# Twelve weight buffers in place of six, and another order of the loads of the last list of blocks

### What does this kernel compute?

```python
x = x + _L0_attn_ref(_layernorm(x), Wq, Wk, Wv)        # x is (4, 1024, 128) f32
x = x + _L0_ffn_ref(_layernorm(x), w_router, b_router, w1, b1, w2, b2)

def _L0_ffn_ref(x, w_router, b_router, w1, b1, w2, b2):
    B, S, D, E = (4, 256, 128, 8); H = 2 * D
    scores = jax.nn.softmax(x @ w_router + b_router, axis=2)
    expert_probs = jnp.max(scores, axis=2)
    expert_idx = jnp.argmax(scores, axis=2)
    h = jax.nn.relu(jnp.einsum('bsd,edh->ebsh', x, w1) + b1[:, None, None, :])
    y = jnp.einsum('ebsh,ehd->ebsd', h, w2) + b2[:, None, None, :]
    onehot = jax.nn.one_hot(expert_idx, E, dtype=x.dtype)
    return jnp.einsum('ebsd,bse->bsd', y, onehot) * expert_probs[..., None]
```

### Which lines change?

There are twelve weight buffers instead of six, as many as buffers for rows. For the last list SP copies the weights of the first four blocks, with the expert's number worked out from the number of the table's block, as the other lists do; then it waits for the last scattered rows and loads the rows of these four blocks; only then does it load the experts' numbers into registers, and goes on with rows and weights of each block in turn. Before, it loaded the experts' numbers first, copied three blocks' weights, and kept the copies three blocks ahead of the rows.

```diff
-    RING, WRING = 12, 6
+    RING, WRING = 12, 12
...
-            AHEAD = 3
+            AHEAD = 4
             sp.wait_ge(listed, 3)
             last_slots = slots_from(mybir.EngineType.SP, FINAL, BLOCKS - FINAL)
+            for n in range(AHEAD):
+                load_weights(FINAL + n, expert_of(last_slots[n]))
+            sp.wait_ge(rows_out[1], scattered(9))
+            for n in range(AHEAD):
+                load_rows(FINAL + n, last_slots[n])
             sp.wait_ge(experts_listed, 1)
             last_experts = experts_from(mybir.EngineType.SP)
-            for n in range(AHEAD):
+            for n in range(AHEAD, BLOCKS - FINAL):
+                load_rows(FINAL + n, last_slots[n])
                 load_weights(FINAL + n, last_experts[n])
-            sp.wait_ge(rows_out[1], scattered(9))
-            for n in range(BLOCKS - FINAL):
-                load_rows(FINAL + n, last_slots[n])
-                if n + AHEAD < BLOCKS - FINAL:
-                    load_weights(FINAL + n + AHEAD, last_experts[n + AHEAD])
```

### Where does the old version spend its time?

One profiled execution on the slowest core, in us unless ns is written; L12 is line 12 of the kernel. 1 busy time (PEld: TensorE's weight loads), 2 busy tenths in 40 slices (PEclk: granted clock), 3 DMA queues, 4 the chain that ended last, 5 costly groups with the idle time before them and its releaser, 6 DMA issues. The chain is left out here.

```text
span 252.3 us, 4539 instructions
## 1 busy us (share of the span) xinstructions
PE 217.1 (86%) x1190; PEld 159.9 (63%) x1190; DVE 140.7 (56%) x516; ACT 119.1 (47%) x293; POOL 96.7 (38%) x158
## 2 busy tenths in 40 slices
PE   7999899999999999999999999999777085767740
PEld 7975557667667667667667766777666074666630
DVE  3893555665665665745786655456799014324450
ACT  2617265565555555555443644654663043323420
POOL 3703021046046045043053055357767705333470
PEclk9999999999999999999999999999999659757895
DMA  4999999999999999970002673252784535333400
GB/s 122 288 225 183 240 243 204 207 214 197 200 223 201 209 195 209 198 149 23 0 23 86 234 237 117 76 180 79 231 266 137 192 112 162 119 109 97 129 20 0
DMA packets 56264, 39.95 MB, mean 158 GB/s; under 512 B 6045, under 2 KB 51744, under 8 KB 56240
## 3 DMA queue, kind: packets, MB, share of 16 engines
q1 hardware_dynamic: 53968, 35.41, 63.7%
q0 software_dynamic: 2272, 4.27, 6.0%
HBM read 7.57 MB, written 22.09 MB: 118 GB/s over the span
## 5 line engine op out<-in xcount | busy, mean ns | idle before, releaser
L972 PE MATMUL ps_st<-qT,keysT 128*128 128x512 f32 x192 | 67.8, 467 | 0.0
L982 PE MATMUL ps_mix<-probsT,xn 128*128 128x512 f32 x128 | 64.8, 595 | 0.0
L400 POOL DMA_INDIRECT out<-block_out,block_in x39 | 38.5, 987 | 50.6 <-DVE block_out L647 41.3
L392 POOL DMA_INDIRECT expert_rows<-pay,position x32 | 32.0, 1001 | 54.4 <-DVE nxt L567 46.5
L771 ACT ACTIVATE probsT<-ps_st 128x512 f32<-128x512 f32 x64 | 38.2, 596 | 30.7 <-PE ps_st L972 28.7
L503 DVE TENSOR_REDUCE neg_max<-ps_max 128x1 bf16<-128x1024 f32 x30 | 36.8, 1226 | 16.3 <-PE ps_max L948 15.7
L972 PEld LDWEIGHTS ps_st<-qT,keysT 128*128 128x128 f32 x192 | 34.1, 189 | 17.5 <-issue 11.0
L982 PEld LDWEIGHTS ps_mix<-probsT,xn 128*128 128x128 f32 x128 | 22.4, 189 | 6.4 <-ACT probsT L771 2.2
L805 ACT ACTIVATE hiddenT<-ps_st,block_w 128x128 f32<-128x128 f32 x58 | 18.2, 364 | 10.5 <-PE ps_st L1054 10.5
L1054 PE MATMUL ps_st<-block_T,block_w 128*128 128x128 f32 x116 | 22.6, 328 | 0.3 <-ACT block_T L798 0.3
L1042 PE MATMUL ps_t<-ident,block_in 128*128 128x128 f32 x24 | 7.5, 312 | 15.7 <-DMA block_in<-expert_rows 15.7
(11 more groups left out here) (136 smaller groups left out, 340.9 us busy)
## 6 DMA issues: line engine op xcount, KB each, us to landing
expert_rows<-pad_rows SPq DMA_DIRECT2D x64, 264.0 KB, 8.2
block_w<-w_sb SPq DMA_DIRECT2D x21, 321.0 KB, 2.6
block_w<-w_sb SPq DMA_DIRECT2D x18, 193.0 KB, 2.1
block_in<-expert_rows SPq DMA_DIRECT2D x39, 66.0 KB, 2.1
w_sb<-in_L_ffn_w SPq DMA_DIRECT2D x1, 1024.0 KB, 11.2
w_sb<-in_L_ffn_w SPq DMA_DIRECT2D x2, 512.0 KB, 11.0
out<-block_out,block_in POOLq DMA_INDIRECT x39, 2.4
x_all<-in_L_attn_x SPq DMA_DIRECT2D x2, 256.0 KB, 3.2
```

Source lines behind the costliest of these rows:

```text
L392: pool.indirect_dma_start(out=table[:, :], out_offset=bass.IndirectOffsetOnAxis(ap=position[:, r % 2, j:j + 1], axis=0), in_=pay[:, r % 2, ...
L400: pool.indirect_dma_start(out=out_rows, in_=block_out[t % RING], in_offset=None, out_offset=bass.IndirectOffsetOnAxis(ap=block_in[t % RING ...
L972: last = pe.matmul(ps_st[c % 2], keysT[:, kh, at:at + P], qT[:, g % 3, qh, :], start=(i == 0), stop=(i == 2))
L982: pe.matmul(ps_mix[:, :], xn[:, (g // PER_BATCH) * KC + c, :], probsT[:, c, :], start=(c == 0), stop=(c == KC - 1)).then_inc(mixed, 1)
```

### How fast was the old version?

| what | value |
|---|---|
| median of 3 runs | 254.51 us (253.38 to 256.74) |
| profiled execution, its own time | 254.25 us |
| span of the profile | 252.3 us |
| busy PE / DVE / ACT / POOL | 217.1 / 140.7 / 119.1 / 96.7 us |
| mean granted TensorE clock | 0.938 of full speed |
| blocks of the last list | 18, from about 190 us to the end |

### What was predicted before the run?

The prediction took a loop through the weight ring to bound the last list, with POOL setting the pace once it opens. The last scatter 17.9 us earlier, less 1 us for gaps, gave 254.5 - 17 = 237.5 us, between 234 and 243.5.

### What happened to the run time?

New time over old: 0.930, so faster.

The changed kernel takes 236.49 us (236.16 to 236.87), the kernel before beside it 254.25 us: a ratio of 0.930, 95% interval 0.9234 to 0.9365. The profiled span went from 252.3 to 234.7 us.

The account below looks back on a forecast made before the run.

Parts of the forecast that it names:

- The copy's wait on the ring bounds the list: Last list of 18 blocks: with six buffers copies wait for the sixth block before; about 2.2 us a block.
- SP's 33.9 us in 19 waits: SP's waits for weight buffers, given as the cost of copying three blocks ahead in the last list.
- The next block's rows stand behind that copy: On SP in the last list, the next block's rows stand behind the waits for weight buffers.
- POOL then sets the pace, at 1.27 us a block: Last list with the loop open: scatters of 0.97 us plus 0.30 limit it, once TensorE's clock is up.
- The 1 us that the forecast took off for gaps: Allowance taken from the 17.9 us gain of the last list, leaving 17 us.
- First scatter near 205, second near 207, last at 227.3: POOL's scatter times in the last list, sixteen at 1.27 us after the second; last 17.9 us earlier than 245.22.
- two or three blocks at the low clock: Start of the last list: TensorE's first blocks run at low clock, putting the second scatter at 207.
- SP's register load begins 1 to 2 us sooner: Before the last list: the load at 190.54 stood behind a copy waiting on the ring, so it can begin sooner.
- The clock staying low is the strongest way to no gain: TensorE idles before the last list; 18 blocks at 2.2 us give about 251 us; within 2% had chance 0.04.

### Why was the prediction right?

The main cause of the measured outcome: before the change, the last list ran in a loop through the weight buffers. SP's queue is in order, and each load of rows stood behind a copy of weights that waited for the output of the block four back, for with six buffers and copies three blocks ahead of the rows its buffer was still in use; with TensorE working one transpose ahead, a turn of that loop, 4.4 us at the least, gave two blocks, over 2 us each. In the last list SP waited 17.7 us for buffers before the change, and not at all after it. The change opens the loop, and the 18 blocks then go at the pace of POOL's scatters, 1.27 us each: the last scatter starts at 227.64 us in place of 245.22, which is the whole gain of 17.6 us in the span (2.1 us of it because the first scatter comes sooner).

How this was shown: the number of blocks that a turn can carry is the number of weight buffers, less the blocks whose weights are copied ahead of the rows, less one (in the new order nothing is copied ahead behind the first four blocks). The time falls with it up to four blocks a turn and hardly from there on, whichever part is edited, and with it fall SP's waits for a weight buffer in the last list (from 192 us on, in one execution of each).

| buffers | copied ahead | blocks a turn | SP's waits, us (times) | us |
|---|---|---|---|---|
| 6 | 3 (the kernel before) | 2 | 17.7 (11) | 254.25 |
| 7 | 3 | 3 | 5.9 (6) | 241.06 |
| 6 | 1 | 4 | 1.5 (2) | 238.48 |
| 6 | none (new order) | 5 | none | 238.15 |
| 12 | 3 | 8 | none | 237.96 |
| 12 | none (the change) | 11 | none | 236.49 |

(The blocks a turn are counted by the weight buffers; with twelve of these the buffers for rows, twelve as well and held until a block is scattered, allow ten.)

- *The copy's wait on the ring bounds the list.* Right as a mechanism: the waits are gone from SP after the change, and with one buffer more in the kernel before, the chain still has turns of 4.4 us but the time falls by 13 us, as three blocks a turn would have it. Its size was misread: the prediction took SP's 33.9 us in 19 waits for the last list's, but 16.2 us of them stand in the lists before it. The 14.0 us of the first list saved nothing, for SP waited as much longer for the second list's rows. The forecast did not use the 33.9 us in its sum. With twelve buffers a copy waits for the block twelve back, not eleven as the prediction has it; nothing hung on that.
- *The next block's rows stand behind that copy.* Right: the rows' load is issued 0.68 us behind the start of the copy that had waited (207.48 and 206.80 in the kernel before), not earlier. The Trainium skill, DMA: Bandwidth & Descriptors, section Anatomy of one DMA — SWDGE (gpsimd) path, says that DMA engines do not wait on semaphores and that the issuing sequencer does so before it dispatches. The trace agrees, here for loads that SP issues.
- *POOL then sets the pace, at 1.27 us a block.* Right: the 18 scatters after the change have gaps of 0.30 to 0.31 us, and the last starts 2.5 us after its input was ready. With six of them left out the time fell to 233.8 us. The 1 us that the forecast took off for gaps had no counterpart.
- *First scatter near 205, second near 207, last at 227.3.* Measured 205.74, 207.10 and 227.64. That the second fits so well is in part luck: the first came 0.7 us later than forecast, and the step to the second was 1.36 us and not 2. The prediction had taken two or three blocks at the low clock, and that fits: the transposes took 0.48 us at 200.36, behind 5.42 us in which TensorE stood idle, and 0.27 us at 204.06.
- *SP's register load begins 1 to 2 us sooner.* Too much: it began at 190.06 in place of 190.54, 0.5 us. Without waits for buffers SP still needed until 190.00 to issue the second list's eight pairs of loads, from 176.90 on as before. The first rows were issued 1.0 us sooner. Little hung on it.
- *The clock staying low is the strongest way to no gain.* It did not: TensorE, no longer waiting for rows, had a mean granted clock of 0.98 from 203 to 225 us against 0.73 before. Kept busy with extra transposes in the kernel before, at a clock of 1.00, it saved 4.9 us; the high clock came along with the open loop and would not have opened it.
- *Where the prediction was incomplete:* it credited the twelve buffers and gave the new order of loads only a small part at the start. Each opens the loop by itself: twelve buffers in the old order take 237.96 us, six in the new order 238.15 us. What both together add, about 1.5 us, is inside the intervals of these runs (0.9234 to 0.9365 against 0.9298 to 0.9401 and 0.932 to 0.943) and stays open; in the profiled executions the first scatter came at 205.74 with both, at 206.46 and 206.77 with one, which would be a part of it.

The Trainium skill, Perfetto Trace Analysis, section Identifying Performance Opportunities, says that the same gap repeating on the engine that should be saturated can mean that memory for the next tile is short, by the number of buffers or the size of tiles. The trace agrees as to the sign: from 201 us on POOL waited 24.7 us in 13 pieces before the change and 5.3 us in 5 after it. But here six buffers were enough once fewer of them were held by copies made ahead (238.48 us).

### What carries over to other kernels?

Copying ahead on an in-order queue takes buffers out of the ring: count the blocks that one turn of the loop can carry (buffers, less what is copied ahead, less what the consumer itself runs ahead) and divide the turn's length by it; only where that exceeds the next engine's time per block do more buffers pay. Here a turn of 4.4 us gives 2.2 us a block with two blocks, 1.5 with three and 1.1 with four, and POOL needs 1.27. Before adding memory, try a shorter distance ahead: here one digit took the kernel from 254 to 238.5 us, nearly as far as six buffers more. Once the loop is open, look for the engine without gaps; here it is POOL. Fewer or cheaper scatters shorten the list further, but not by much: POOL ends 2.5 us behind the last output, six scatters less gave 2.7 us, and SP issues a pair of loads every 1.27 us too (202.64 to 203.91 in the changed kernel). Beyond that the list would have to start sooner.

### What did the runs show of the hardware?

In several profiles TensorE got a block's rows in the last list far later after their issue than its neighbours': 3.54 us in the kernel before, 3.43 us with seven weight buffers in it, 3.53 us in the changed kernel with six scatters left out, against about 1.9 us for the others in a turn of the kernel before. In a closed loop that is paid in full (the turn that held it in the kernel before took 6.96 us, 220.47 to 227.43, part of it because TensorE's products then took 0.93 us in place of 0.56); in the changed kernel POOL's backlog hides such a wait: TensorE stood 1.23 us, until 215.04, for rows issued at 211.49, and POOL went on without a gap. In all four profiles 0.02 MB on one of the queues that the profile calls "instruction" moved between issue and arrival of the late rows (q8, in the kernel with six scatters left out q14). That it makes them late is not shown: nothing was run to test it.
